# A feed-forward stage in which Pool's multiplication by the gates waits for VectorE's normalisation of a later tile

**Trace summary.** The page is one execution under the profiler, slowest core; times in us unless marked ns, Lnnn a source line. Parts: engine busy times, 40 slices in busy tenths (PEclk is TensorE's granted clock), DMA queues, the critical chain, the costliest instruction groups (busy, mean ns, idle before and its releaser), DMA issues.

```text
span 485.9 us, 18823 instructions
## 1 busy us (share of the span) xinstructions
PE 430.2 (89%) x7202; PEld 344.2 (71%) x7202; DVE 377.6 (78%) x1489; ACT 235.0 (48%) x677; POOL 220.0 (45%) x369
## 2 busy tenths in 40 slices
PE   6999999999999999987857666666699999999996
PEld 6889999999888888964325544454457677777775
DVE  6777888877777777673048999999589999999994
ACT  1123444445444444544447777777544444444442
POOL 5656666665555566544033333333033333333331
PEclk8899999999999999995566999999999999999999
DMA  5786333354345685421342443300000000000000
GB/s 152 228 223 207 98 97 93 95 133 127 121 135 157 188 231 166 129 69 66 124 151 81 115 116 101 92 24 3 1 7 16 18 17 18 17 18 16 19 18 22
DMA packets 50408, 45.08 MB, mean 93 GB/s; under 512 B 3792, under 2 KB 42384, under 8 KB 50192
## 3 DMA queue, kind: packets, MB, share of 16 engines
q1 hardware_dynamic: 49920, 43.79, 31.2%
q10 hardware_dynamic: 400, 0.10, 0.1%
HBM read 31.19 MB, written 10.58 MB: 86 GB/s over the span
## 4 chain that ended last, share of the span: by engine, by line
PE 73%; DVE 15%; issue 5%; DMA 3%; ACT 2%; POOL 1%; DVEq 0%; SPq 0%; ACTq 0%
PE psum L1041 7%; PE psum L848 6%; PE psum L1030 6%; PE psum L921 6%; PE psum L1031 6%; PE psum L849 6%; PE psum L952 4%; DVE arena L727 4%; PE psum L1019 3%; PE psum L1027 3%; DVE v_blk L300 3%; PE psum L917 3%; PE psum L975 2%; PE psum L930 2%; PE psum L897 2%
## 5 line engine op out<-in xcount | busy, mean ns | idle before, releaser
L448 POOL TENSOR_TENSOR arena<-arena 128x512 f32<-128x512 f32 x32 | 33.6, 1052 | 77.7 <-DVE arena L734 41.3
L455 POOL TENSOR_TENSOR arena<-arena,half 128x1 f32<-128x1 f32 x32 | 17.6, 550 | 83.9 <-DVE arena L812 83.9
L699 DVE SCALAR_TENSOR_TENSOR arena<-row_sb,arena,psum 128x128 f32<-128x128 f32 x128 | 36.8, 382 | 20.9 <-PE psum L921 20.8
L848 PE MATMUL psum<-arena 128*128 128x129 f32 x256 | 53.0, 289 | 0.0
L849 PE MATMUL psum<-arena 128*128 128x129 f32 x256 | 49.5, 274 | 0.0
L478 ACT ACTIVATE pos_st<-psum 128x512 f32<-128x512 f32 x32 | 19.1, 597 | 55.4 <-PE psum L952 52.9
L412 POOL TENSOR_TENSOR arena<-arena,half 128x1 f32<-128x1 f32 x32 | 17.6, 550 | 57.8 <-DVE arena L658 57.8
L1041 PE MATMUL psum<-w_sb,arena 128*128 128x128 f32 x320 | 41.1, 275 | 1.7 <-ACT arena L558 1.7
L1003 PE MATMUL psum<-v_blk,arena 128*32 128x36 f32 x1024 | 17.0, 207 | 28.0 <-DVE arena L739 27.0
L848 PEld LDWEIGHTS psum<-arena 128*128 128x128 f32 x256 | 40.4, 198 | 0.8
L1041 PEld LDWEIGHTS psum<-w_sb,arena 128*128 128x128 f32 x320 | 38.4, 192 | 3.4 <-ACT arena L558 2.2
(11 more groups left out here) (149 smaller groups left out, 1262.7 us busy)
## 6 DMA issues: line engine op xcount, KB each, us to landing
arena<-in_ctx_main SPq DMA_DIRECT2D x32, 512.0 KB
pos_scratch<-pos_st SPq DMA_DIRECT2D x32, 256.0 KB, 3.2
pos_sb<-pos_scratch SPq DMA_DIRECT2D x64, 128.0 KB, 2.8
k_blk<-k_all SPq DMA_DIRECT2D x64, 32.0 KB
out_x<-x_all SPq DMA_DIRECT2D x32, 64.0 KB, 1.5
pos_sb<-in_mask SPq DMA_DIRECT2D x1, 1028.0 KB, 5.4
arena<-piece_scratch SPq DMA_DIRECT2D x64, 9.1 KB
w_sb<-in_weights SPq DMA_DIRECT2D x1, 964.0 KB, 6.4
```

Source lines behind the costliest of these rows:

```text
L448: pool.tensor_tensor(z_sb[:, slot, :].rearrange("p (h j) -> p h j", h=HEADS), sc[:, slot, :].rearrange("p (h j) -> p h j", h=HEADS), mx[:, ...
L699: dve.scalar_tensor_tensor(t_sb[:, slot, b, :], ROW("xbv"), g_sb[:, slot, b, D:GW], t_bank[:, b * D:(b + 1) * D], ALU.mult, ALU.add).then_ ...
L848: mm(o, c_sb[:, slot, b, 0, 0:D], c_sb[:, slot, b, 0, :], start=True, stop=False)
```

**Timings so far.**

| what | before |
|---|---|
| median of 3 runs | 487.75 us (486.72 to 488.89) |
| the profiled execution's own time | 487.79 us |
| its span in the trace | 485.9 us |
| PE busy over the span | 430.2 us (89%) |
| DVE busy over the span | 377.6 us (78%) |
| ACT, POOL busy over the span | 235.0 us, 220.0 us |
| feed-forward stage, 330 to 470 us: PE busy | 131.51 of 140.00 us |
| the same stretch: DVE, POOL busy | 126.05 us, 50.13 us |

**Task.**

```python
def _L0_ffn_ref(x, router_w, router_b, routed_w1, routed_w3, routed_w2, shared_w1, shared_w3, shared_w2):
    BEST_K = 2
    def _expert(xf, w1, w3, w2):
        return jax.nn.silu(xf @ w1) * (xf @ w3) @ w2
    ...
    logits = xf @ router_w + router_b
    topk_vals, topk_idx = jax.lax.top_k(logits, BEST_K)
    sparse = jnp.full_like(logits, -jnp.inf)
    sparse = sparse.at[jnp.arange(T)[:, None], topk_idx].set(topk_vals)
    gates = jax.nn.softmax(sparse, axis=-1)
    routed = jax.vmap(_expert, in_axes=(None, 0, 0, 0))(xf, routed_w1, routed_w3, routed_w2)
    routed_out = jnp.einsum('etd,te->td', routed, gates)
    shared_out = jax.vmap(_expert, in_axes=(None, 0, 0, 0))(xf, shared_w1, shared_w3, shared_w2).sum(axis=0)
    return (routed_out + shared_out).reshape(B, S, D)
x = x + _L0_xattn_ref(_layernorm(x, axis=-1), ctx_1024, ...)
x = x + _L0_attn_ref(_layernorm(x, axis=-1), ...)
x = x + _L0_ffn_ref(_layernorm(x, axis=-1), ...)
```

**Modification.** One wait is added in POOL's `gate`. At iteration i POOL's multiplication for tile i-2 now also waits until DVE has written `x3` of tile i (`x3_done` counts i+1), which DVE does at the beginning of its iteration i+1. `cap` holds the count at 32 for the last two iterations. No instruction of any engine is added, removed or resized.

```diff
@@ -454,6 +454,7 @@
                     pool.wait_ge(ve3_done, i + 1)
                     pool.tensor_tensor(rs3[:, slot:slot + 1], ve3[:, slot:slot + 1], half[:], ALU.pow).then_inc(rs3_done, 1)
                 if on(2):
+                    pool.wait_ge(x3_done, cap(i + 1))
                     pool.wait_ge(sg_done, i - 1)
                     pool.wait_ge(gates_done, i - 1)
                     pool.tensor_tensor(sgg[:, slot, :].rearrange("p (e n) -> p e n", e=EXPERTS), sg[:, slot, 0:FR].rearrange("p (e n) -> p e n", e=EXPERTS),
```

**Predicted.** VectorE and Pool were taken to bound the steady feed-forward stage at 4.02 us per iteration. The 0.64 saved is paid back and 0.11 added, over some 28 tiles 3 us, giving 490.8 us, range 487.0 to 492.5.

**Outcome.** The kernel now needs 0.56% more time.

The changed kernel takes 489.93 us (median of 15 runs, 488.31 to 492.29), the kernel before, timed beside it, 487.32 us (15 runs): 1.0056 times as long, with a 95% interval of 1.004 to 1.0071 (the quotient of the two medians is 1.0054). That is 2.6 us slower, between 1.9 and 3.5 by the interval.

What follows compares the result with a forecast made beforehand.

Steps and rivals of the forecast that it cites:

- VectorE and Pool set the pace in a closed loop: Steady feed-forward stage: VectorE and Pool hold each other in a loop of 4.02 us per iteration, TensorE nearly as full.
- TensorE's room: Feed-forward stage: TensorE busy 131.51 of 140 us, 8.5 us idle, so little can be won.
- the normalisation would run alone in 0.34: VectorE's normalisation, no longer beside Pool's multiplication, takes 0.34 us and ends 0.64 us earlier.
- the comparison would be held in every iteration: VectorE's 64-element comparison could start near 387.45 but is held by Pool's multiplication until 388.40; the 0.64 is paid back.
- The size of the loss per iteration: Steady feed-forward iteration: the signal and the serial order add 0.11 us, 3 us over some 28 of 32 tiles.
- the signal from VectorE to Pool: Between the normalisation's end and the start of Pool's multiplication: about 0.12 us; a longer one adds 0.05 per iteration.
- slower by over 0.5%: Whole kernel: chance 0.58, against 0.33 for within 0.5% and 0.09 for faster by over 0.5%.
- The way to the other side: Steady state: comparison not held, TensorE the limit, about a third of its 8.5 us idle returns, 485.0 us; no separate chance.

**Why the prediction was right.**

The main cause is that the change moved a collision and did not remove it. Pool's multiplication by the gates (128 x 512, 1.04 us) holds certain instructions of VectorE until it ends. Before, that was the normalisation, 0.98 us instead of 0.35. After, it is the 64-element comparison that ranks the logits, 0.94 instead of 0.20. Both orders leave VectorE held until Pool is done. In the new one Pool ends 0.57 later, counted from the start of the normalisation (1.47 and 0.90), since the normalisation and a signal now lie ahead of its start. In exchange the short instructions up to and with the comparison, which took 0.49 behind Pool's end, now lie beside Pool, and 0.01 is left. One iteration went from 4.02 to 4.11 us. From the fourth normalisation to the last, 28 iterations, the traces show 112.84 us before and 115.29 after: 2.45 of the measured 2.6.

- That VectorE and Pool set the pace in a closed loop, and TensorE only nearly: right. Once the hold was taken off the comparison, by giving it an operand in PSUM (which leaves the router's bias out on that side), the iteration fell to 3.94 and TensorE's own starts became the limit. Before, TensorE had 0.08 us to spare per iteration, although it was busy for 109.88 of 110 us of the steady stage in the trace. The forecast read TensorE's room from another figure, busy 131.51 of 140 us; nearly all of those 8.5 us of idle time lie ahead of the steady iterations, 8.4 of them before 360 us.
- That the normalisation would run alone in 0.34: right, 0.35 in all 32 tiles.
- That the comparison would be held in every iteration, as it was at the end of the stage before: right from the third tile on, 0.93 us on average. With an operand in PSUM the same comparison took 0.20 beside the same multiplication, and the next instruction with two SBUF tensors was held instead.
- The size of the loss per iteration, 0.11, was a little high; it is 0.09. From the start of the normalisation to the instruction behind the comparison it was 0.98 and 0.41 before; it is 0.35, a signal of 0.08, 1.04 of Pool and 0.01 after. The mis-sized term is the signal from VectorE to Pool, put at 0.12. The forecast was 490.8 us, 0.9 above the measured 489.93: about half of that is the size per iteration, and 0.4 is the kernel before, 487.75 us when it was forecast and 487.32 timed beside the change.
- That the kernel would be slower by over 0.5%, with a chance of 0.58: it is 0.56% slower, and the interval, 0.4 to 0.71%, reaches to both sides of that border. On which side of it the change falls is not clear of the noise, so that part is luck; that it is slower is not.
- The way to the other side, that the comparison is not held, TensorE becomes the limit and the time is 485.0, did not come by the change itself. Made to happen with the operand in PSUM, it took 485.74 us. That the two figures lie so close is luck: 485.0 came from a third of the 8.5 us that lie ahead of the steady iterations, while the room there is 0.08 us in each of 28, or 2.2 us.
- Not part of the forecast, but the strongest rival afterwards: that the product of the hidden layer waits for the multiplication that now ends later. With the product freed from it, which leaves the gates out of the routed experts, the kernel still took 490.9 us, 1.0056 times the kernel before, as with the change alone.

The Trainium skill, "SBUF — State Buffer", section "Who interferes with whom", states that a VectorE instruction with two SBUF inputs contends with a GpSimd instruction that reads SBUF, and that one with at most one SBUF input outside the two-port modes does not; the same page's "Summary: rules for kernel authors" adds that the second one to issue is blocked until the first finishes. Beside Pool's multiplication the traces agree: with two SBUF tensors the comparison took 0.94 us beside Pool, with one in PSUM 0.20, and the statistics with one SBUF input 0.28, as without Pool. The section on who interferes also names `tensor_scalar` among the operations that can enter the two-port modes; the normalisation is one, and took 0.98 us beside Pool and 0.35 alone. Beside Pool's short power instruction an instruction with two SBUF inputs was not held for as long as the power showed (last section); there the measurement decides.

The wait also proved useful in another company. With the next tile's statistics moved into the time that Pool multiplies, the full computation took 486.24 us, 0.9961 times the kernel before; the same move without the new wait showed no change clear of the noise (1.0003, interval 0.9979 to 1.0028).

**What to carry to other kernels.**

When two engines collide, look at what will stand beside the long instruction after a reorder, before pricing what the first victim gains: a hold that only changes its victim is not won back (here 0.64 us of hold became 0.73, as the long instruction also starts later). If the long instruction must lie beside something, put work there that is seen to run unheld: here that was the statistics, with one SBUF input, and the comparison with one operand in PSUM. One SBUF tensor alone was no safe sign, as the normalisation has one and was held. And a rare event of the trace, such as the drained pipeline at the end of a stage, can show the collision that a change will make regular.

**What the runs showed of the hardware.**

In these traces not every Pool instruction holds a two-input instruction of VectorE for as long as its span lasts. Pool's power of one column shows 0.55 us, and the two-input L821 of 8 elements runs inside it in 0.17, as long as its counterpart L820 took at the end of the stage with Pool idle (timelines, first after, then before):

```profile
388.54 0.55 POOL L455 TENSOR_TENSOR arena<-arena,half 128x1 f32<-128x1 f32 x1 [1.98 <-DVE arena L813]
388.68 0.17 DVE L821 SCALAR_TENSOR_TENSOR arena<-arena 128x8 f32<-128x8 f32 x1
```

```profile
474.73 0.17 DVE L820 SCALAR_TENSOR_TENSOR arena<-arena 128x8 f32<-128x8 f32 x1
```

And a `tensor_scalar` of one element per partition, the difference of the two largest logits in the run whose comparison has an operand in PSUM, went through beside Pool's multiplication in 0.20 us, 0.40 before Pool ended, where the one of 128 elements, the normalisation, is held. Why these two escape was not tried.
